# Order of the work in the first stage, and gate products made inside two layer norms, in a five-part network on one core

**Profiler page.** One profiled execution on the slowest core, in us unless ns is written; L12 is line 12 of the kernel. 1 busy time (PEld: TensorE's weight loads), 2 busy tenths in 40 slices (PEclk: granted clock), 3 DMA queues, 4 the chain that ended last, 5 costly groups with the idle time before them and its releaser, 6 DMA issues. The chain is left out here.

```text
span 2502.0 us, 55750 instructions
## 1 busy us (share of the span) xinstructions
PE 2187.2 (87%) x22710; PEld 1542.4 (62%) x22710; DVE 1823.9 (73%) x2576; ACT 1671.5 (67%) x2610; POOL 564.3 (23%) x262
## 2 busy tenths in 40 slices
PE   6588999999999999999847868779589999999998
PEld 3454455444544444544335747665479999999998
DVE  3438888898888888888556355662678888888886
ACT  3468888888888888888742243331467777777776
POOL 0124444444444444344200011330000000000000
PEclk9589999999999999999857978999599999999999
DMA  5177677777777777787410000000222222222220
GB/s 172 54 212 223 191 217 212 218 210 204 220 209 222 209 201 221 211 223 203 115 54 1 2 9 2 1 14 11 82 99 72 72 71 71 72 71 71 70 70 24
DMA packets 113320, 305.69 MB, mean 122 GB/s; under 512 B 20479, under 2 KB 57465, under 8 KB 112554
## 3 DMA queue, kind: packets, MB, share of 16 engines
q1 hardware_dynamic: 113066, 302.13, 41.8%
HBM read 169.11 MB, written 80.65 MB: 100 GB/s over the span
## 5 line engine op out<-in xcount | busy, mean ns | idle before, releaser
L722 ACT ACTIVATE la_hid<-ps,la_b 128x904 f32<-128x904 f32 (+1 forms) x480 | 450.4, 988 | 69.2 <-PE ps L577 68.2
L1658 PE MATMUL ps<-ls_xm,ls_w_in_parts 128*128 128x226 f16 x3072 | 467.0, 261 | 12.6 <-DVE ls_xm L1739 8.6
L1666 PE MATMUL ps<-ls_state_parts,ls_w_rec_parts 128*128 128x226 f16 x2976 | 447.0, 258 | 0.0
L1685 ACT ACTIVATE ls_gates<-ps,ls_bias 128x226 f32<-128x226 f32 x768 | 301.0, 445 | 126.1 <-PE ps L1666 125.9
L577 PE MATMUL ps<-la_pairs,la_w 32*64 32x452 f32 x3584 | 309.1, 567 | 45.3 <-ACT la_hid L722 42.5
L1658 PEld LDWEIGHTS ps<-ls_xm,ls_w_in_parts 128*128 128x128 f16 x3072 | 294.5, 97 | 22.0 <-issue 9.2
L1666 PEld LDWEIGHTS ps<-ls_state_parts,ls_w_rec_parts 128*128 128x128 f16 x2976 | 284.7, 96 | 6.0
L590 PE MATMUL ps<-la_hid,la_w 128*32 128x452 f32 x1856 | 247.2, 557 | 1.0 <-ACT la_opened L728 1.0
L551 POOL TENSOR_TENSOR la_P<-la_S,la_top 113x904 f32<-113x904 f32 x64 | 153.3, 2395 | 262.4 <-DVE la_top L825 262.4
L577 PEld LDWEIGHTS ps<-la_pairs,la_w 32*64 32x64 f32 x3584 | 74.1, 130 | 185.6 <-issue 111.6
L728 ACT ACTIVATE la_opened<-ps,la_b 128x904 f32<-128x904 f32 x128 | 129.9, 1015 | 68.5 <-PE ps L590 62.2
(11 more groups left out here) (292 smaller groups left out, 4363.0 us busy)
## 6 DMA issues: line engine op xcount, KB each, us to landing
la_pairs<-la_maps SPq DMA_DIRECT2D x224, 452.0 KB, 6.1
la_gate<-la_opened SPq DMA_DIRECT2D x448, 113.0 KB, 3.8
ls_w_all<-ls_weights SPq DMA_DIRECT2D x32, 904.0 KB, 4.1
la_maps<-la_ST SPq DMA_DIRECT2D x32, 791.0 KB
la_maps<-la_S SPq DMA_DIRECT2D x32, 791.0 KB
ls_m_all<-ls_masks SPq DMA_DIRECT2D x32, 456.0 KB, 3.6
la_maps<-la_Cr SPq DMA_DIRECT2D x32, 395.5 KB
la_maps<-la_Cl SPq DMA_DIRECT2D x32, 395.5 KB
```

The costliest lines, as they stand in the source:

```text
L722: act.activation(hid[:, u % 4, 0:n], ps[:, bank:bank + n, 0:HALF], ACT.Gelu_apprx_tanh, bias=b1[:])\
L1658: mm = pe.matmul(out_j, w_in_parts[:, w, e, j, :], xm[:, t % 2, e, :, x, 0:N], start=((w, x) == PASSES[0]), stop=(t == 0 and (w, x) == PAS ...
L1666: mm = pe.matmul(out_j, w_rec_parts[:, w, e, j, :], state_parts[:, x, e], start=False, stop=((w, x) == PASSES[-1]))
L1685: return act.activation(dst, ps[:, n % 3 * 2 + j // 2, j % 2 * 256:j % 2 * 256 + C], ACT.Tanh if j == 3 else ACT.Sigmoid, bias=bias[:, e, ...
```

**Starting point.**

| | before |
|---|---|
| median of 3 runs | 2507.98 us (2504.2 to 2511.65) |
| profiled execution | 2503.89 us |
| its span | 2502.0 us |
| PE busy | 2187.2 us (87%) |
| DVE busy | 1823.9 us (73%) |
| ACT busy | 1671.5 us (67%) |
| first stage | 0 to about 75 us |
| norm and start of expert choice | 1284 to 1345 us |
| norm and start of the LSTM stage | 1762 to 1820 us |

**Reference program.**

```python
h = _L0_tok_ref(x, ...)                  # 32 images 96x96 -> 36 tokens of 128, then a layer norm with gain and shift
h = jnp.concatenate([h, txt], axis=1)    # + 77 text rows: (32, 113, 128)
h = h + _L0_attn_ref(_layernorm(h), ...) # logic attention
h = h + _L0_ffn_ref(_layernorm(h), ...)  # expert choice
h = h + _L1_attn_ref(_layernorm(h), ...) # relative attention
h = h + _L1_ffn_ref(_layernorm(h), ...)  # LSTM experts, chosen by a router

# expert choice begins with
S = jax.nn.softmax(x @ Wg, axis=-1)      # Wg 128 x 8
G, I = jax.lax.top_k(jnp.swapaxes(S, 1, 2), k)
# the LSTM experts begin with
logits = flat_x @ router_w + router_b    # router_w 128 x 8
top_vals, top_idx = jax.lax.top_k(logits, 2)
rw = jax.nn.softmax(top_vals, axis=1)
```

**Modification.** In the first stage TensorE waits for the three weight tensors only (48, not 96); ScalarE and VectorE wait for bias, gain and shift. All embeddings and token turns come ahead of the row turns, except that the rows of group 0 are turned before the tokens of the last group. ScalarE moves the turned rows of a group one group later and loads its table of functions ahead. `norm_and_turn` takes a gate matrix if wanted: behind the transposes of group g TensorE makes the eight products of group g-1, and the last eight at the end, into the free end of each PSUM bank. The readers of the scores take them from there. The route matrix, its bias and the order are loaded ahead of the LSTM norm. The LSTM cells are cleared after the low part of the input weights is made, and only their second half.

```diff
-def norm_and_turn(nc, name, h, hT, ps, ident, eps, hn=None):
+def scores_of(ps):
+    return ps[0:N, :, 4 * N:4 * N + 32].rearrange("p k (i e) -> p k i e", e=8)
+
+def norm_and_turn(nc, name, h, hT, ps, ident, eps, hn=None, gate=None, gate_in=None, gate_count=0):
...
+                def gate_products(g):
+                    if g == 0:
+                        pe.wait_ge(gate_in, gate_count)
+                    for k in range(2 * g, 2 * g + 2):
+                        pe.wait_ge(s["moved"], k + 1)
+                        for i in range(4):
+                            mm = pe.matmul(ps[0:N, k, 4 * N + 8 * i:4 * N + 8 * i + 8], hT[:, 4 * k + i, :], gate[:],
+                                           start=True, stop=True)
+                    mm.then_inc(s["gated"], 1)
+                    if g == G - 1:
+                        pe.wait_ge(s["gated"], G)
...
+                    if gate is not None and g:
+                        gate_products(g - 1)
+                if gate is not None:
+                    gate_products(G - 1)
...
# front, TensorE
-                pe.wait_ge(s["weights_in"], 96)
+                pe.wait_ge(s["weights_in"], 48)
                 for g in range(G):
...
                     embed(g, range(3, 12))
-                    if g >= 2:
-                        turn_rows(g - 2)
+                turn_rows(0)
                 turn_tokens(G - 1)
-                turn_rows(G - 2)
-                turn_rows(G - 1)
+                for g in range(1, G):
+                    turn_rows(g)
# front, ScalarE
-                act.wait_ge(s["weights_in"], 96)
+                act.preload_act_table_set("sqrt_and_others")
+                act.wait_ge(s["small_in"], 48)
...
                         norm_rows(g - 1)
-                        move_rows(g - 1)
+                    if g >= 2:
+                        move_rows(g - 2)
                 root(G - 1, row_ln, N, "row_var", "row_std")
+                move_rows(G - 2)
                 norm_rows(G - 1)
                 move_rows(G - 1)
# expert choice
-        norm_and_turn(nc, "ec_norm", h, hT, ps, ident, eps, hn)
+        norm_and_turn(nc, "ec_norm", h, hT, ps, ident, eps, hn, w_gate, gate_in, 16)
...
-                for b in range(B):
-                    mm = pe.matmul(ps[0:N, 0, b * E:(b + 1) * E], hT[:, b, :], w_gate[:], start=True, stop=True)
-                mm.then_inc(s["scores_made"], 1)
...
-                dve.wait_ge(s["scores_made"], 1)
-                scores = ps[0:N, 0, 0:B * E].rearrange("p (b e) -> p b e", e=E)
-                steps.done(dve.tensor_reduce(peak[:], scores, AX_X, ALU.max))
+                scores, by_bank = scores_of(ps), peak[:].rearrange("p (k i) -> p k i", i=4)
+                steps.done(dve.tensor_reduce(by_bank, scores, AX_X, ALU.max))
# LSTM experts
-        norm_and_turn(nc, "ls_norm", h, hT, ps, ident, eps)
+        norm_and_turn(nc, "ls_norm", h, hT, ps, ident, eps, gate=w_route, gate_in=route_in, gate_count=48)
...
-                pe.wait_ge(s["route_in"], 48)
-                for b in range(T):
-                    mm = pe.matmul(ps[0:N, 6, b * E:(b + 1) * E], hT[:, b, :], w_route[:], start=True, stop=True)
-                mm.then_inc(s["logits_made"], 1)
...
-                act.wait_ge(s["zero_set"], 3)
+                act.wait_ge(s["zero_set"], 1)
...
-                signal(dve, dve.memset(cells[:], 0.0), s["zero_set"], 3)
...
                 dve.tensor_tensor(w_in_parts[:, 1], w_in[:], w_in_parts[:, 0], ALU.subtract).then_inc(s["w_in_low"], 1)
+                signal(dve, dve.memset(cells[:, :, 1], 0.0), s["zero_set"], 3)
```

More of the change, by code:

```diff
@@ L114, in norm_and_turn @@
         t = ln_tiles(ph, "ln", N)
-        names = "stats_done var_ready std_ready scale_ready dve_step by_act by_dve turned moved".split()
+        names = "stats_done var_ready std_ready scale_ready dve_step by_act by_dve turned moved gated".split()
         s = {n: ph.sem(n) for n in names}
@@ L194, in front @@
         tok_ln, row_ln = ln_tiles(ph, "tok", NT), ln_tiles(ph, "row", N)
-        names = ("weights_in tokens_made tokT_ready tok_turned tok_stats tok_var tok_std tok_scale tok_normed gained h_ready "
+        names = ("weights_in small_in tokens_made tokT_ready tok_turned tok_stats tok_var tok_std tok_scale tok_normed gained h_ready "
                  "row_stats row_var row_std row_scale row_normed row_turned hT_ready tok_step row_step").split()
@@ L215, in _ @@
                     if g == 0:
-                        sp.dma_start(bias[:], dram["tok_bias"]).then_inc(s["weights_in"], 16)
-                        sp.dma_start(gain[:], dram["tok_gain"].partition_broadcast(NT)).then_inc(s["weights_in"], 16)
-                        sp.dma_start(shift[:], dram["tok_shift"].partition_broadcast(NT)).then_inc(s["weights_in"], 16)
+                        sp.dma_start(bias[:], dram["tok_bias"]).then_inc(s["small_in"], 16)
+                        sp.dma_start(gain[:], dram["tok_gain"].partition_broadcast(NT)).then_inc(s["small_in"], 16)
+                        sp.dma_start(shift[:], dram["tok_shift"].partition_broadcast(NT)).then_inc(s["small_in"], 16)
                     sp.dma_start(h[NT:N, images(g), :], dram["txt"][images(g)].rearrange("b t d -> t b d")).then_inc(txt_in[g], 16)
@@ L346, in shifts @@
                                       ALU.add).then_inc(s["h_ready"], 1)
-                dve.wait_ge(s["weights_in"], 96)
+                dve.wait_ge(s["small_in"], 48)
                 for g in range(G + 1):
@@ L975, in expert_choice @@
         place_no = sb("place_no", [N, PLACES])
-        consts_in = ph.sem("consts_in")
+        consts_in, gate_in = ph.sem("consts_in"), ph.sem("gate_in")
         with ph.block() as block:
@@ L979, in _ @@
             def _(sp):
-                sp.dma_start(w_gate[:], dram["ec_w_gate"]).then_inc(consts_in, 16)
+                sp.dma_start(w_gate[:], dram["ec_w_gate"]).then_inc(gate_in, 16)
                 sp.dma_start(place_no[:], dram["ec_place_no"].partition_broadcast(N)).then_inc(consts_in, 16)
@@ L999, in expert_choice @@
         result = sb("result", [128, 2 * GROUPS, E, D])
-        names = ("scores_made shifted raised gate_ready rows_made chosen turned_back place_ready hot_ready weighted_ready "
+        names = ("shifted raised gate_ready rows_made chosen turned_back place_ready hot_ready weighted_ready "
                  "gathered chosen_x_ready turned back_ready hid_zero hid_made hid_ready out_made out_ready put_back added dve_step").split()
@@ L1057, in put_back @@
                     mm.then_inc(s["put_back"], 1)
-                pe.wait_ge(consts_in, 96)
-                for b in range(B):
-                    mm = pe.matmul(ps[0:N, 0, b * E:(b + 1) * E], hT[:, b, :], w_gate[:], start=True, stop=True)
-                mm.then_inc(s["scores_made"], 1)
+                pe.wait_ge(consts_in, 80)
                 pe.wait_ge(s["gate_ready"], 1)
@@ L1146, in _ @@
                 dve.memset(hid[:], 0.0).then_inc(s["hid_zero"], 1)
-                dve.wait_ge(s["scores_made"], 1)
-                scores = ps[0:N, 0, 0:B * E].rearrange("p (b e) -> p b e", e=E)
-                steps.done(dve.tensor_reduce(peak[:], scores, AX_X, ALU.max))
-                dve.tensor_tensor(gate[:], scores, peak[:].unsqueeze(2).broadcast_to(wide), ALU.subtract).then_inc(s["shifted"], 1)
+                scores, by_bank = scores_of(ps), peak[:].rearrange("p (k i) -> p k i", i=4)
+                steps.done(dve.tensor_reduce(by_bank, scores, AX_X, ALU.max))
+                dve.tensor_tensor(gate[:].rearrange("p (k i) e -> p k i e", i=4), scores,
+                                  by_bank.unsqueeze(3).broadcast_to([N, B // 4, 4, E]), ALU.subtract).then_inc(s["shifted"], 1)
                 dve.wait_ge(s["raised"], 1)
@@ L1538, in lstm_experts @@
         w_in, w_rec = sb("w_in", [D, E, 4, D]), sb("w_rec", [D, E, 4, D])
-        w_in_loaded, w_rec_loaded = ph.sem("w_in_loaded"), ph.sem("w_rec_loaded")
+        w_route, b_route, order = sb("w_route", [D, E]), sb("b_route", [N, E]), sb("order", [N, E])
+        w_in_loaded, w_rec_loaded, route_in = ph.sem("w_in_loaded"), ph.sem("w_rec_loaded"), ph.sem("route_in")
         with ph.block() as block:
@@ L1542, in _ @@
             def _(sp):
+                sp.dma_start(w_route[:], dram["ls_w_route"]).then_inc(route_in, 16)
+                sp.dma_start(b_route[:], dram["ls_b_route"].partition_broadcast(N)).then_inc(route_in, 16)
+                sp.dma_start(order[:], dram["ls_order"].partition_broadcast(N)).then_inc(route_in, 16)
                 sp.dma_start(w_in[:], dram["ls_w_in"]).then_inc(w_in_loaded, 16)
                 sp.dma_start(w_rec[:], dram["ls_w_rec"]).then_inc(w_rec_loaded, 16)
-        norm_and_turn(nc, "ls_norm", h, hT, ps, ident, eps)
-        w_route, b_route, order = sb("w_route", [D, E]), sb("b_route", [N, E]), sb("order", [N, E])
+        norm_and_turn(nc, "ls_norm", h, hT, ps, ident, eps, gate=w_route, gate_in=route_in, gate_count=48)
```

(9 more changed lines are left out.)

**Effect.** Run time went down by 0.8%.

The changed kernel takes 2485.67 us, the median of 20 runs (2477.11 to 2506.54); the kernel before, run beside it, takes 2505.59 us (20 runs, 2497.88 to 2523.15). The ratio is 0.992, with a 95% interval from 0.9901 to 0.9939: 15 to 25 us faster. The profiled execution has a span of 2487.5 us against 2502.0 us, 14.5 us less.

A forecast was written before the change was run, and what follows sets the result against it. Three short stages, separated by barriers, each add their length directly to the end, with VectorE's round limiting the first and ScalarE the routing. Gains of 12 + 2.3 + 6.6, about 21 us, gave 2487 us, range 2480 to 2496.

The forecast's parts named there:

- 12 us in the first stage: First stage: last embedding no longer waits for normed rows; last statistics start near 52 us, not 64.27; 12 us gained.
- 2.3 us by expert choice: After the norm: 12.3 us of products go, 7.5 come back, clears stand before the first reduction; 2.3 us gained.
- 6.6 us by the LSTM routing: LSTM routing: logits come earlier by about 7 us, then ScalarE becomes the last wait; 6.6 us is left.
- TensorE's earlier start: First stage: without the wait for the shift vector, TensorE begins 1 to 2 us before 14.77 us.
- The last embedding starts near 38.5 us: First stage: TensorE, freed of waiting for and turning normed rows until 46.9 us, embeds the last group from near 38.5.
- VectorE's round of about 8.9 us a group: First stage: VectorE's own round, about 8.9 us a group, becomes the limit.
- each norm ends 7.5 us later: Norms with gate products: TensorE is free 1.02 us per 3.77 us group, products take 3.1; each norm ends about 7.5 later.
- VectorE's clears now on the path: Expert choice: the clears, 1.76 us and a small one, hidden until now, stand before the first reduction.
- ScalarE's splits of the weights as the last wait: LSTM routing: ScalarE splits both weights, 3.60 us each, before its exponential and becomes the last wait.
- The long stages are untouched: Long logic attention and LSTM loop, most of the span: not touched; a slower case had the attention disturbed by some 0.5%.

The follow-up runs named there:

- the first four experiments: First stage alone against kernel before: 2501.37 us. Against changed kernel: old first stage, 2507.37; all products behind the norm's transposes, 2500.28; LSTM loads inside norm's block, 2489.4.

**Why the prediction was right, and where it missed.**

The forecast was 2487 us, range 2480 to 2496, as a sum of 12 us in the first stage, 2.3 us by expert choice and 6.6 us by the LSTM routing, 21 us in all. The measured median is 2485.67 us against 2505.59 us for the kernel before run beside it, 19.9 us faster. The main cause is waits taken out of three short stages that barriers join to the rest: in the profiled executions the first stage gives 9.5 us, the start of expert choice 3.1 and the start of the LSTM stage 5.7, 18.3 us together. That the median lies within 1.4 us of the forecast is in part luck: the sum was about 1 us too large, the single terms were off both ways, and the base of 2508 us, from 3 runs, was 2.4 us above the later median of the kernel before. Each of the two halves was run by itself: with the first stage's changes alone the logic attention starts at 72.4 us and not at 82.4, and with the gate products alone both later stages are shorter by 3.1 and 5.4 us. The whole took 8 us less with the first alone (3 to 17 by its interval); for the second alone the times show no gain clear of their scatter (2507.37 us against 2509.26), and only the traces show it.

- *TensorE stood for normed rows before it embedded the last group; freed of that, 12 us.* The mechanism is right: VectorE's two waits for tokens, 6.65 us ahead of the third group and 4.34 us ahead of the last, are gone. The size is too large: 9.5 us in the pair of traces, and 9.5 to 11.3 over all of them. The last token statistics start at 53.49 us where 52 was forecast, and 64.27 was before. Two things are missing. First, TensorE's earlier start was counted for 1 to 2 us (three rounds of 8.9 us ahead of 52 put the first token statistics at 25.3; they came at 27.24) and is worth next to nothing: it starts at 12.90 us and not at 14.77, and then waits 2.7 us for the second group's images, ahead of which the first group's tokens are not turned. With that earlier start alone the attention starts at 82.85 us, against 82.36. Second, ScalarE's moves of turned rows, put off by a group, pile up ahead of the last row norm: with each move put ahead of the next row norm the stage is 1.0 us shorter, counted from the first token statistics. The forecast took the tail behind the last token statistics as unchanged; it grew from 18.1 us to 19.4.
- *The last embedding starts near 38.5 us, and VectorE's round of about 8.9 us a group becomes the limit.* The round is right: in the changed kernel the token statistics of the four groups start at 27.24, 35.84, 44.67 and 53.49 us, 8.6 to 8.8 apart. It is not VectorE's work alone, as in each round VectorE stands for ScalarE's norm of the tokens (1.19 us in each of the last three). The embedding was put too early: TensorE's own round is nearly as long, it starts the embeddings of the second, third and last group at 24.14, 32.82 and 41.41 us. That costs nothing here, since VectorE still finds its tokens ready.
- *The products don't hide whole: each norm ends 7.5 us later.* Right, and a little better: 6.8 us. With nothing between the transposes it would be 11.5: with all products behind the last transpose the LSTM norm takes 31.0 us to the next block, against 26.3 changed and 19.5 before.
- *Expert choice 2.3 us, with VectorE's clears now on the path.* It is 3.1 us, as the norm grew less than forecast. The clear of 1.76 us did come onto the path: the first reduction follows it with no other wait.
- *Routing 6.6 us, with ScalarE's splits of the weights as the last wait.* The wait is the one forecast: VectorE stands 1.36 us for the exponential, which has a table load of 1.28 us ahead of it besides the splits. The gain is 5.7 us, and two errors stand against each other in it. From the norm's start to the first masked input 7.8 us are gained, 1.2 more than forecast. The step that was left out is the load queue: three more loads are issued in the block ahead of the norm, and the norm waits for that block's end, so it starts 4.9 us after the last addition and not 2.8, and 2.1 us are lost. With the loads issued inside the norm's block it starts 1.6 us after it, and the stage is 3.3 us shorter than in the changed kernel.
- *The long stages are untouched.* Right for their instructions, but not for their time in one execution. The two profiles differ by 14.5 us and not 18.3, since one run of 162 matmuls in relative attention took 23.3 us at a granted clock of 0.71, and 18.5 us at 1.00 before. Over 20 runs of each kernel the medians are 19.9 us apart, near what the stages give.

**What to carry to other kernels.**

Where phases are joined by barriers, forecast each phase by itself, from its start to its last wait, and count the issue of loads ahead of a barrier as part of it: three small loads more moved the start of the next phase by 2.1 us here, 1.4 of them for their own issue. Work moved into the idle time of another phase is hidden only as far as the engine that does it is free group by group: with 1 us idle in 3.8, each norm here grew by 6.8 us for 12.3 us of products, and by 11.5 with all of them at its end. A gain of under 1% in a kernel whose clock varies is read from distances between instructions in the traces and from many runs, not from one pair of times, and what an earlier start is worth isn't known until the next load, and what stands behind it in the engine's order, has been looked at.

**What the runs showed of the hardware.**

TensorE's granted clock differs between executions of the same instructions in a stretch where the engine never stands. 904 matmuls of relative attention took 26.5 us at 1.00 (26.31 us busy; the 2.4 GHz level) in the changed kernel, and 41.2 us at 0.54 (41.01 us busy; nearly all at the 1.2 GHz level) in the kernel that differs from it by the place of one move in the first stage. Ahead of the stretch both had the same work at 0.89 and 0.90. Six traces have it at 1.00, four of them from the chip of the first four experiments, and the two traces of the other chip have it at 0.54; two are too few to say that it is the chip. A second stretch of that section was slow in one (39.1 us) and fast in three (34.2 us) of the traces of one and the same chip, so the level changes between executions on a chip too. In "TensorE: Matmul & The Clock Gate", section "What's actually happening", the Trainium skill ties the higher level to a busy array and the lower to an idle one. The 1.00 stretch agrees, the 0.54 one does not, and neither does the run of 64 instructions of the gate products, busy 12.30 us of 13 at 0.50 in the kernel before. What sets the clock in such a stretch stays open; no run here tells it.

Over this kernel 0.001 of mean granted clock goes with 1.88 us, by the line through 67 runs, and that accounts for nearly all of the spread of equal kernels (2498.3 to 2530.21 us for the one before): 1.9 us of scatter is left.
